# First gathers into the residual rows' space, a reload of those rows, and the edges of the second pass in its first 36 steps

## The chip, the cores and the metric

The kernel runs on one core of one Trainium2 chip. The metric is the device time of one execution in microseconds (us); smaller is better. The engines are PE (TensorE, matrix products), DVE (VectorE), ACT (ScalarE), POOL (GpSimd) and SP (SyncE); each has its own queue of instructions that it works off in order, and they meet only through semaphores. POOL issues the gathers (indirect DMAs), SP and ACT the plain DMAs.

## The reference

One layer of a graph transformer in float32: 3125 nodes (25 tiles of 128 rows) with 256 channels, 50000 edges sorted by destination. A graph attention, a linear attention over all nodes and the input are added, then a mixture of eight experts (two for each token) is added.

```python
xn = layernorm(x)
h = (xn @ W).reshape(N, 4, 64); a_src, a_dst = scores of h by head
e = leaky_relu(a_src[src] + a_dst[dst])          # 50000 edges and N self loops
e = exp(e - segment_max(e, dst)[dst])
gnn = segment_sum(e / segment_sum(e, dst)[dst] * h[src], dst) + bias
mix = normalised second-order linear attention(xn) @ Wproj.T + bproj   # 8 heads of 32
x = x + gnn + mix
y = layernorm(x); top 2 of 8 gate scores, softmax of the two
x = x + sum over the two experts of prob * (relu(y @ W1.T + b1) @ W2.T + b2)
```

## The kernel before

The program is written out by hand for each engine; the order of a queue is the order of the code.

**Start (to 224 us).** Normalised rows are projected to `h`, which is stored to DRAM as `h_d`. The scores of the edges are collected, their maxima found and the weights `wm` of the messages made. `res` (25 tiles of 256 columns) holds the residual rows, `x` plus two biases that POOL adds (L849, L852).

**Edges.** The sorted edges are cut into 440 groups of 128, and four groups make a batch (110 batches, two accumulators per batch). For a batch `gather(b)` on POOL issues four indirect DMAs (L882) that bring 128 rows of `h_d` each, 256 columns, into one of eight buffers `gb` in the arena; before it fills a buffer again it waits for `s_agg`, the sum of the batch eight before. ACT scales the rows by the weights of their edges (`scaled_messages`, L1023; half of them by DVE in the second pass, L1960), DVE makes one-hot rows (L1952), PE sums (`aggregate`, L1332), and DVE adds the sums to `acc` (`accumulate`, L1942).

**First pass (steps 3 to 28).** Each step takes one tile of nodes through the linear attention's key side and two batches of edges: 52 batches. Four batches more lie in four steps between the passes.

**Second pass (steps n = 0 to 56).** The query side goes through blocks of 512 nodes, 14 rounds r of four steps c. The last two rounds (n = 48 to 55) have 128 columns instead of 512. In a step PE makes `pair_sums` (L1531), ACT squares them (L1146), PE uses the squares of the step before (`use`, L1543) and makes one small product (`gram_products`, `half_shifts`, `denominators` at c = 0, 1, 2). DVE has `gram_terms` (L2134) and `quotients` (L2141) at c = 0 and `inverses` (a reciprocal, L2147) at c = 3. From r = 2 on `mix_out` (PE, L1500) and `add_mixed` (DVE, L2151) of one tile stand at c = 2 and c = 3. PE's next `gram_products` waits until the tiles added so far are in `res` (`s_mor`). `edges(step)` spreads the last 54 batches at EN/ED batches per step.

**Tail.** When all sums are in, DVE forms the factors `f1`, `f2`, and goes through five chunks of five tiles: scale `acc` by `f1` (L2229), add the node's own rows (`own_rows`, scaled by `f2` on DVE for the first chunk, L2228, and on POOL for the others, L905) and the residual rows (L2231, or on POOL, L909), take the statistics (L2240, L2243, L2245). ACT normalises, PE transposes (L1579) and makes gate scores (L1585), DVE takes the best two (`best`, L2204 to L2210). After the last chunk (L2253) the tokens are ranked and placed, and 56 expert tiles of 128 tokens run, the first of them with L1616.

**Weights.** SP loads 16.8 MB of expert weights over arena space that has become free, in three pieces.

Of the kernel before, what the change touches and what calls it, by code (L numbers as in the profile page):

```python
# [49 lines left out]
EN, ED = 27, 28  # L50
# [74 lines left out]
def gps_layer(nc, x, src, dst, wcat, wgt, att_src, att_dst, gbias, bqkv, wpt, bproj, temp,  # L125
# [20 lines left out]
    with ctx:  # L146
# [116 lines left out]
        gb = [view(A, RG0 + u * SB * TE * ACOL, SB * TE * ACOL, "p (k c) -> p k c", c=ACOL) for u in range(NBUF)]  # L263
# [16 lines left out]
        assert KD * NP % W1P == 0 and (RG0 - KD * NP) % W1P == 0 and (WEND - RG0) % W1P == 0  # L280
# [59 lines left out]
        bres_s = view(A, OH0 + 260, D)  # L340
        bres2 = view(A, OH0 + 516, D)
# [54 lines left out]
        early = whole + S_A - S_T  # L396

# [29 lines left out]
        s_x = [sem(f"node_rows_loaded{c}") for c in range(XC)]  # L427
        s_w = sem("projection_weights_loaded")
# [82 lines left out]
        s_hl = sem("own_rows_loaded")  # L511
# [20 lines left out]
        FX_BASE = [16 * SB * TE * len(range(u, NBT, NBUF)) for u in range(NBUF)]  # L532
# [27 lines left out]
        s_bias = sem("biases_added")  # L560
# [80 lines left out]
        resf = res[:, :, :].rearrange("p t c -> p (t c)")  # L641
# [43 lines left out]
        def _(sp):  # L685
# [91 lines left out]

            sp.wait_ge(s_hst, 16 * NT)
            for b in range(NBK):
                sp.wait_ge(s_tq, KD * (b + 1))  # L780
                sp.wait_ge(s_y, KD * (b + 1))
                for g in range(KD):
                    n = width(b) // P
                    sp.dma_start(hall[:, g, b * BW:b * BW + width(b)].rearrange("p (t c) -> p t c", t=n),
                                 ap(h_d, b * BW * D + g * P, [[D, P], [P * D, n], [1, P]])).then_inc(s_hl, 16)
# [17 lines left out]
            for c in range(LC):  # L803
# [3 lines left out]
                if c == LC - 1:  # L807
                    sp.dma_start(out[(NT - 1) * P:N, :], res[0:TAIL, NT - 1, :]).then_inc(s_res, 16)
                if c:
                    store_normalized(c - 1)  # L810
            store_normalized(LC - 1)
            load_weights(0, KD * NP, W1P)
            sp.wait_ge(s_pos, 1)
# [7 lines left out]
        def _(pool):  # L821
# [26 lines left out]
            pool.wait_ge(s_bres, 16 * 2)  # L848
            st(pool.tensor_tensor(bres_s, bres_s, bres2, ALU.add))  # L849
            for t in range(NT):  # L850
                pool.wait_ge(s_xn, t + 1)
                pool.tensor_tensor(res[:, t, :], res[:, t, :], bres_s, ALU.add).then_inc(s_bias, 1)  # L852

# [19 lines left out]
            pool.wait_ge(s_scd, 16 * 4)  # L873
            pool.wait_ge(s_sided, 7)

            def gather(b):
                u = b % NBUF
                if b >= NBUF:
                    pool.wait_ge(s_agg, SB * (b - NBUF + 1))
                for k in range(SB * TE):  # L880
                    j = b * SB * TE + k
                    pool.indirect_dma_start(gb[u][:, k, 0:D], None, h_d,  # L882
                                            bass.IndirectOffsetOnAxis(tsrc[:, j:j + 1], 0)).then_inc(s_gg[u], 16)

            pool.wait_ge(s_sh, 1)
            pool.wait_ge(s_mxd, 16)
            for u in range(2):
                idx = bass.IndirectOffsetOnAxis(gs_i[:, u:u + 1], 0)
                pool.indirect_dma_start(sl_sco[:, u].rearrange("p w c -> p (w c)"), None, scr_d, idx).then_inc(s_slg, 16)
            pool.wait_ge(s_slg, 16 * 6)  # L890
            pool.wait_ge(s_mxd, 32)
            for u in range(2):
                idx = bass.IndirectOffsetOnAxis(gs_i[:, u:u + 1], 0)
                pool.indirect_dma_start(sl_max[:, u].rearrange("p w c -> p (w c)"), None, max_d, idx).then_inc(s_slg, 16)
            pool.wait_ge(s_dpu, NL)
            for b in range(NBT):
                gather(b)


            pool.wait_ge(s_fin, 2)  # L900
            pool.wait_ge(s_hl, 16 * KD * NBK)
            for c in range(1, LC):
                for g in range(KD):
                    v = own_rows(c, g).rearrange("p t (h c) -> p t h c", c=GD)
# [1470 lines left out]
```

## Time and profile before

| what | value |
|---|---|
| time, median of 3 runs | 1343.34 us (1338.61 to 1344.3) |
| the profiled execution: its own time | 1343.36 us |
| its span in the trace | 1341.6 us |
| share of the span busy: PE, DVE, POOL, ACT | 86%, 62%, 54%, 54% |
| POOL's row gathers, line L882 | 440, first at 224.47 us, last at 802.82 us |
| chain that ended last: PE, POOL, DVE | 63%, 14%, 9% of the span |

A share of the span is an average over stages in which different engines set the pace. Times inside the execution are counted from the start of its span. The last column of a timeline row gives the idle time of the engine just before the row and what ended it.

### The profile page before, as it was taken

The page shows a single profiled execution, that of the slowest core. Times are in us where ns is not written, and L with a number is a line of the kernel's source. Part 1 is how long each engine was busy: PE and PEld are TensorE (multiplying, and loading weights), DVE is VectorE, ACT ScalarE, POOL GpSimd, SP SyncE. Part 2 cuts the span into 40 slices and gives each one's busy share as a digit, 9 for nine tenths or more (in the row PEclk, how much of TensorE's full clock was granted, in tenths as well). Part 3 has the DMA queues.
Part 4 walks back from the last instruction along what each step waited for, and adds up shares of the span by engine and source line. Part 5 has one row for each costly group of instructions (what it writes and reads, how often), then busy time and mean ns, then how long its engine had stood idle before and what let it go on. Part 6 is the DMA issues. An engine that isn't in the chain of part 4 may idle for free.

```text
span 1341.6 us, 25439 instructions
## 1 busy us (share of the span) xinstructions
PE 1156.5 (86%) x7867; PEld 836.8 (62%) x7868; DVE 827.7 (62%) x1654; ACT 722.0 (54%) x2441; POOL 729.6 (54%) x690
## 2 busy tenths in 40 slices
PE   5978845888889867999999994557999999999996
PEld 4645533555555544445444463557999999999995
DVE  7798887988899974656565667974333232333331
ACT  2700114988899985877768773422333333333331
POOL 5577312777777777777777773502333333333321
PEclk9888955899999999999999998558999999999998
DMA  7654584333333333334343434951222212212211
GB/s 222 205 172 133 188 315 166 101 95 96 97 103 104 101 105 103 103 117 118 116 118 99 118 117 196 355 182 32 41 34 36 37 30 35 39 28 36 37 19 13
DMA packets 69680, 146.32 MB, mean 109 GB/s; under 512 B 15864, under 2 KB 43852, under 8 KB 68428
## 3 DMA queue, kind: packets, MB, share of 16 engines
q0 software_dynamic: 34688, 74.47, 21.7%
q1 hardware_dynamic: 33116, 67.96, 14.4%
q10 hardware_dynamic: 1776, 2.65, 0.6%
q8 instruction: 52, 0.85, 0.3%
q14 instruction: 48, 0.39, 0.1%
HBM read 125.55 MB, written 20.41 MB: 109 GB/s over the span
## 4 chain that ended last, share of the span: by engine, by line
PE 63%; POOL 14%; DVE 9%; issue 5%; DMA 5%; ACT 2%; SPq 1%; DVEq 0%; POOLq 0%; ACTq 0%
PE ps L1627 15%; PE ps L1637 14%; POOL arena L882 13%; PE ps L1332 8%; PE ps L1531 4%; PE ps L1543 4%; PE ps L1268 4%; PE ps L1500 2%; PE ps L1237 1%; PE ps L1277 1%; ACT arena L1023 1%; DMA arena<-h_d,tables 1%; PE ps L1516 1%; PE ps L1521 1%; PE ps L1548 1%
## 5 line engine op out<-in xcount | busy, mean ns | idle before, releaser
L882 POOL DMA_INDIRECT arena<-h_d,tables x440 | 445.5, 1013 | 158.9 <-issue 128.6
L1023 ACT ACTIVATE arena<-arena 128x64 f32<-128x64 f32 x1296 | 321.4, 336 | 30.5 <-DMA arena<-h_d,tables 30.4
L1332 PE MATMUL ps<-arena 128*128 128x264 f32 x880 | 221.6, 395 | 12.3 <-DVE acc L1942 6.6
L929 POOL DMA_INDIRECT out<-acc,tables x56 | 89.7, 1602 | 253.7 <-DVE acc L2334 235.3
L1627 PE MATMUL ps<-acc 128*128 128x128 f32 x1792 | 210.6, 276 | 0.0
L1627 PEld LDWEIGHTS ps<-acc 128*128 128x128 f32 x1792 | 206.1, 193 | 0.1
L1332 PEld LDWEIGHTS ps<-arena 128*128 128x128 f32 x880 | 162.7, 192 | 66.1 <-issue 37.5
L1637 PE MATMUL ps<-arena,acc 128*128 x896 | 202.5, 379 | 0.0
L1199 ACT ACTIVATE acc<-ps,b_s 128x128 f32<-128x128 f32 x448 | 127.7, 368 | 119.6 <-PE ps L1627 119.6
L1637 PEld LDWEIGHTS ps<-arena,acc 128*128 128x128 f32 x896 | 166.2, 190 | 20.1
L2322 DVE COPY acc<-arena 128x1024 f32 x112 | 80.0, 715 | 121.7 <-PE ps L1627 121.1
L1146 ACT ACTIVATE arena<-ps 128x1024 f32<-128x1024 f32 (+1 forms) x112 | 98.3, 929 | 58.8 <-PE ps L1531 58.4
L1942 DVE TENSOR_TENSOR acc<-acc,ps 128x264 f32 x220 | 93.1, 423 | 58.6 <-PE ps L1332 45.3
L2331 DVE TENSOR_TENSOR acc<-ps,arena 128x256 f32<-128x256 f32 x56 | 23.8, 424 | 161.0 <-PE ps L1637 161.0
L1929 DVE TENSOR_TENSOR arena<-arena,ps 128x1920 f32<-128x1920 f32 x50 | 107.5, 2149 | 19.3 <-ACT ps L1058 19.3
L1190 ACT COPY acc<-ps 128x256 f32<-128x256 f32 x56 | 20.8, 372 | 170.2 <-PE ps L1616 170.2
L1349 PE MATMUL ps<-arena 128*128 128x512 f32 (+1 forms) x200 | 74.8, 519 | 27.3 <-ACT arena L1070 27.3
L858 POOL DMA_INDIRECT arena<-asr_d,arena x64 | 70.3, 1099 | 28.4 <-issue 19.2
L1349 PEld LDWEIGHTS ps<-arena 128*128 128x128 f32 x200 | 37.7, 199 | 63.4 <-issue 61.9
L1268 PE MATMUL ps<-arena 128*100 128x328 bf16 x384 | 66.1, 325 | 11.2 <-DVE arena L1871 8.3
L1952 DVE TENSOR_TENSOR arena<-iota_f,tables 128x512 f32<-128x512 f32 x110 | 75.2, 684 | 0.0
L1361 PE MATMUL ps<-arena 128*32 128x512 f32 (+1 forms) x400 | 55.0, 622 | 16.8 <-DVE arena L1929 16.6
(376 smaller groups left out, 1545.7 us busy)
## 6 DMA issues: line engine op xcount, KB each, us to landing
arena<-dl_d SPq DMA_DIRECT2D x20, 640.0 KB, 8.1
arena<-lo_d SPq DMA_DIRECT2D x16, 656.0 KB, 4.0
arena<-h_d,tables POOLq DMA_INDIRECT x440, 2.8
arena<-in_w SPq DMA_DIRECT2D x4, 1664.0 KB, 11.5
arena<-in_w SPq DMA_DIRECT2D x4, 1632.0 KB, 25.3
arena<-hi_d SPq DMA_DIRECT2D x16, 287.0 KB, 4.5
h_d<-arena SPq DMA_DIRECT2D x25, 128.0 KB, 4.3
xn_d<-acc SPq DMA_DIRECT2D x5, 640.0 KB, 4.5
```

Of the source, the lines that this page charges most:

```text
L882: pool.indirect_dma_start(gb[u][:, k, 0:D], None, h_d, bass.IndirectOffsetOnAxis(tsrc[:, j:j + 1], 0)).then_inc(s_gg[u], 16)
L929: pool.indirect_dma_start(out, bass.IndirectOffsetOnAxis(pidx[:, j:j + 1], 0), ys[j % 2], None, bounds_check=N - 1, oob_is_err=False, comp ...
L1023: ins = A_.activation(v, v, ACT.Copy, scale=wm[:, m + k, h:h + 1])
L1146: A_.activation(zsq[n % 2][:, 2 * half:2 * half + 2, 0:w], ps[:, 2 * half:2 * half + 2, 0:w], ACT.Square)\
L1199: last = A_.activation(hT[u][:, c, :], ps[:, 1 + 2 * u + n_, (c % 4) * P:(c % 4 + 1) * P], ACT.Relu, bias=b1_s[:, ds(ej * HC + c, 1)])
L1268: last = MM(ps[0:NT * GH, n % 5, 0:EF], tsp[:, s, :], lob[i // 2 % LB][:, col], start=(s == 0), stop=(s == 2))
L1332: last = MM(ps[:, 6 + s, 0:ACOL], oh[b % OB][:, m, :], gb[u][:, m, :], start=(k == 0), stop=(k == TE - 1))
L1349: last = MM(o_, xT[:, k, t * P:(t + 1) * P], wq_s[:, k, s], start=(k == 0), stop=(k == KD - 1))
L1627: last = MM(ps[:, 1 + 2 * (u % 2) + n_, c * P:(c + 1) * P], w1c[n_][:, k, c * P:(c + 1) * P], xfT[u % 2][:, k, :], start=(k == 0), stop=(k ...
L1637: last = MM(ps[:, 5 + u % 2, 0:D], hT[u % 2][:, c, :], w2_s[:, ds(e, 1), c, :].rearrange("p o n -> p (o n)"), start=(c == 0), stop=(c == H ...
L1929: V.tensor_tensor(phi[g].rearrange("p h (r i) -> p h r i", i=MD)[:, :, 1:SQ], k0, k1, ALU.mult).then_inc(s_phi, 1)
L1942: V.tensor_tensor(q, q, ps[:, 6 + s, 0:ACOL], ALU.add).then_inc(s_accd, 1)
```

## The change

The first six batches of gathers no longer go into the ring of eight buffers. They go into six buffers laid over `res`, once the normalised rows have been made from it, and are issued early: four batches before the two gathers of scores, two between those and the two of maxima, and a seventh batch, into the ring, before the wait for the local one-hots. `res` is loaded again from `x` when the first six batches are summed, and the biases are added by DVE in steps n = 1 to 6 of the second pass. The 54 batches of that pass run at three in two steps, so that they end at n = 35 (`S_X` = 36). The tail's factors and its first four chunks are placed at fixed steps behind that, with their statistics, transposes (two tiles at a time) and gate scores; POOL has no arithmetic in the tail any more. The fifth chunk's own rows are loaded into a space of their own and scaled by ACT.

```diff
-EN, ED = 27, 28
+EN, ED = 3, 2
+EB, GO = 6, 5
...
+        gb += [view(resf, u * GBW, GBW, "p (k c) -> p k c", c=ACOL) for u in range(EB)]
...
+        S_X = -(-(NBT - early) * ED // EN)
+        OWN_AT = (S_X + 2, S_X + 5, S_X + 9, S_X + 13)
+        ADD_AT = (S_X + 6, S_X + 10, S_X + 14, S_X + 18)
+        TURN_AT = tuple(S_X + 10 + 4 * c + k for c in range(3) for k in range(3))
+        BEST_AT = (S_X + 14, S_X + 18)
...
+        def buf(b):
+
+            return NBUF + b if b < EB else (b - EB + GO) % NBUF
...
+            sp.wait_ge(s_agg, SB * EB)
+            for c in range(XC - 1):
+                a, b = c * XW, (c + 1) * XW
+                sp.dma_start(res[:, a:b, :], xt[:, a:b, :]).then_inc(s_x[c], 16)
...
-            sp.wait_ge(s_mor, NT)
-            load_weights(KD * NP, RG0, W1P)
-            sp.wait_ge(s_accd, NS)
-            load_weights(RG0, WEND, W1P)
...
+            sp.wait_ge(s_accd, NS)
...
+            load_weights(RG0 + OWN, WEND, W1P)
...
+            sp.wait_ge(s_mor, NT)
+            sp.wait_ge(s_gs, PAIRS)
+            load_weights(KD * NP, RG0, W1P)
...
             def gather(b):
-                u = b % NBUF
-                if b >= NBUF:
+                u = buf(b)
+                if b >= EB + NBUF:
                     pool.wait_ge(s_agg, SB * (b - NBUF + 1))
...
+            for b in range(EB - 2):
+                gather(b)
+            pool.wait_ge(s_scd, 16 * 4)
...
+            for b in range(EB - 2, EB):
+                gather(b)
...
+            gather(EB)
             pool.wait_ge(s_dpu, NL)
-            for b in range(NBT):
+            for b in range(EB + 1, NBT):
                 gather(b)
-
-
-            pool.wait_ge(s_fin, 2)
-            pool.wait_ge(s_hl, 16 * KD * NBK)
-            for c in range(1, LC):
...
+                if n == S_X:
+                    logits2()
+                if n == S_X + 1:
+                    factors()
+                if n - 2 in ADD_AT:
+                    scales(ADD_AT.index(n - 2))
+                if n in OWN_AT:
+                    own_sums(OWN_AT.index(n))
+                if n in ADD_AT:
+                    rows2(ADD_AT.index(n))
```

On POOL, at the gathers of scores (`scr_d`) and maxima (`max_d`), the queue before reads (`local_onehots_used` is the semaphore that freed the arena space of the ring):

```order
L889 DMA acc<-scr_d,small 128x1024 [waits neighbour_values_moved,side_products_read,maxima_stored,score_rows_stored,h_rows_stored]
L889 DMA acc<-scr_d,small 128x1024
L894 DMA acc<-max_d,small 128x1280 [waits maxima_stored,slot_rows_gathered]
L894 DMA acc<-max_d,small 128x1280
L882 DMA arena<-h_d,tables 128x256 [waits local_onehots_used]
L882 DMA arena<-h_d,tables 128x256 x31
L882 DMA arena<-h_d,tables 128x256 [waits messages_summed]
L882 DMA arena<-h_d,tables 128x256 x3
```

The same place on POOL in the changed kernel:

```order
L934 DMA res<-h_d,tables 128x256 [waits normalized_tiles,side_products_read,h_rows_stored]
L934 DMA res<-h_d,tables 128x256 x15
L944 DMA acc<-scr_d,small 128x1024 [waits maxima_stored,neighbour_values_moved,score_rows_stored]
L944 DMA acc<-scr_d,small 128x1024
L934 DMA res<-h_d,tables 128x256 x8
L951 DMA acc<-max_d,small 128x1280 [waits maxima_stored,slot_rows_gathered]
L951 DMA acc<-max_d,small 128x1280
L934 DMA arena<-h_d,tables 128x256 [waits edge_scores_loaded]
L934 DMA arena<-h_d,tables 128x256 x3
L934 DMA arena<-h_d,tables 128x256 [waits local_onehots_used]
L934 DMA arena<-h_d,tables 128x256 x27
L934 DMA arena<-h_d,tables 128x256 [waits messages_summed]
```

Twenty-eight gathers now stand ahead of the wait for `local_onehots_used`, and 28 behind it ahead of the first wait for a sum (32 before).

On DVE, in steps n = 42 to 44 of the second pass, the changed kernel has (L2258 is `add_mixed`, L2254 `inverses`, L2241 and L2248 `gram_terms` and `quotients`; the rest belongs to the tail, where before no such row stood ahead of the last L2151):

```order
L2258 TENSOR_TENSOR res<-res,ps 128x256 [waits mix_projected,vector_steps]
L2327 TENSOR_TENSOR res<-res,acc 128x1280 [waits mix_added]
L2330 BN_STATS arena<-res 128x6 [waits own_messages_added]
L2330 BN_STATS arena<-res 128x6 x4
L2333 BN_AGGR small<-arena 128x2 [waits vector_steps]
L2333 BN_AGGR small<-arena 128x2 x4
L2335 TENSOR_SCALAR small<-small 128x5 [waits vector_steps]
L2254 RECIPROCAL arena<-arena 128x512 [waits denominators_in_sbuf]
L2258 TENSOR_TENSOR res<-res,ps 128x256 [waits mix_projected,vector_steps]
L2241 SCALAR_TENSOR_TENSOR arena<-ps,sk,arena 128x512 [waits denominators_summed,gram_products]
L2248 SCALAR_TENSOR_TENSOR arena<-ps,sv,arena 128x512 [waits mix_numerators]
L2341 RECIPROCAL small<-deviations 128x5 [waits deviations2_ready]
```

A chunk's residual sum and statistics have moved in between the two `add_mixed` of a round, ahead of the reciprocal.

## Rows read from the trace of the kernel before

**Rows 1.** Windows by stage: busy us of each engine (instructions), granted clock, DMA, GB/s.
```profile
524.00:807.00 283.00, 279.81 (x1486) 140.93 (x1483) 169.51 (x271) 218.41 (x605) 214.42 (x215) 0.99 0.38 112
...
922.50:1328.00 405.50, 405.50 (x2790) 380.14 (x2791) 121.49 (x220) 148.05 (x503) 139.01 (x107) 1.00 0.20 34
```

**Rows 2.** The gather line, to 300, to 500 and whole; its landing times.
```profile
L882 POOL DMA_INDIRECT arena<-h_d,tables x55: 949/953/1785, 224.5 to 299.0; - x55
...
L882 POOL DMA_INDIRECT arena<-h_d,tables x207: 949/953/1785, 224.5 to 499.3; - x104
...
L882 POOL DMA_INDIRECT arena<-h_d,tables x440: 949/953/1785, 224.5 to 802.8; - x147
...
DMA to landing us min/median/max: 2.6/2.8/4.0
```

**Rows 3.** Timeline, first pass: start, duration, engine, line, operands.
```profile
256.97 0.68 DVE L1952 TENSOR_TENSOR arena<-iota_f,tables 128x512 f32<-128x512 f32 x1
...
257.06 1.42 POOL L882 DMA_INDIRECT arena<-h_d,tables  x1 [0.30 <-issue]
```

**Rows 4.** Timeline of ACT, first pass: two step starts and a wait.
```profile
253.05 0.47 ACT L1058 COPY ps<-arena 128x384 f32<-128x384 f32 x1
...
262.85 0.47 ACT L1058 COPY ps<-arena 128x384 f32<-128x384 f32 x1
...
270.23 3.93 ACT L1023 ACTIVATE arena<-arena 128x64 f32<-128x64 f32 x16 [1.32 <-DMA arena<-h_d,tables]
```

**Rows 5.** Timeline of PE: the sum of batch 6.
```profile
271.62 1.95 PE L1332 MATMUL ps<-arena 128*128 128x264 f32 x8
```

**Rows 6.** Timeline of PE, second pass: two step starts with mix_out.
```profile
603.75 1.14 PE L1531 MATMUL ps<-arena,pairf 32*128 32x512 f32 x8
...
608.66 1.14 PE L1531 MATMUL ps<-arena,pairf 32*128 32x512 f32 x8
```

**Rows 7.** Groups by line on DVE, 524 to 807, and the reciprocal whole.
```profile
L1942 DVE TENSOR_TENSOR acc<-acc,ps 128x264 f32 x104 | 44.1, 424 | 49.0 <-PE ps L1332 38.2 <-issue 8.9 <-DVE arena L2147 1.7
...
L2151 DVE TENSOR_TENSOR res<-res,ps 128x256 f32<-128x256 f32 x22 | 9.3, 421 | 49.1 <-PE ps L1500 48.8
...
L2141 DVE SCALAR_TENSOR_TENSOR arena<-ps,sv,arena 128x512 f32<-128x512 f32 (+1 forms) x13 | 9.2, 710 | 0.0
...
L2147 DVE RECIPROCAL arena<-arena x14: 945/3344/3346, 541.0 to 815.0; 128x512 f32<-128x512 f32 x12, 128x128 f32<-128x128 f32 x2
```

**Rows 8.** The chain that ended last, 800 to 925: start, duration, what.
```profile
819.01 2.02 PE ps L1332 x8
...
827.15 3.48 DVE arena L2228 x2
...
860.06 1.50 DVE acc L2229
...
861.97 1.48 DVE res L2236 x2
...
863.47 1.74 DVE arena L2240 x5
...
867.31 1.50 DVE acc L2229
...
885.51 0.20 DVE egap L2253
...
922.49 0.69 PE ps L1616 x2
```

**Rows 9.** Timeline of POOL before its row gathers.
```profile
175.79 0.95 POOL L889 DMA_INDIRECT acc<-scr_d,small  x1 [27.47 <-DMA scr_d<-arena]
...
196.78 0.95 POOL L894 DMA_INDIRECT acc<-max_d,small  x1 [17.51 <-DMA max_d<-acc]
...
224.47 0.96 POOL L882 DMA_INDIRECT arena<-h_d,tables  x1 [25.16 <-PE ps L1411]
```

**Rows 10.** Window 175 to 200: columns as in rows 1.
```profile
175.00:200.00 25.00, 14.26 (x189) 10.51 (x189) 18.95 (x35) 4.60 (x8) 5.42 (x4) 0.59 0.82 294
```

More of the change, by code:

```diff
@@ L531, in gps_layer @@
         s_fx = s_gg
-        FX_BASE = [16 * SB * TE * len(range(u, NBT, NBUF)) for u in range(NBUF)]
+        FX_BASE = [16 * SB * TE * sum(buf(b) == u for b in range(EB, NBT)) for u in range(NBUF)]
         assert NBUF == 2 * JB
@@ L2151, in add_mixed, with residual_biases @@
                 V.tensor_tensor(res[:, m, :], res[:, m, :], ps[:, 5, 0:D], ALU.add).then_inc(s_mor, 1)
+            accv = acc[:, :].rearrange("p (t c) -> p t c", c=ACOL)
+            eden, emax = accv[:, :, D:D + GH], accv[:, :, D + GH:ACOL]
+            a_s = nas[:, :, 0:GH]
+            def residual_biases(c):
+                if c < 0:
+                    dve.wait_ge(s_bres, 32)
+                    st(V.tensor_tensor(brow[0], brow[0], brow[1], ALU.add))
+                    return
+                if c == 0:
+                    for u in range(XC):
+                        dve.wait_ge(s_x[u], 32)
+                q = slice(c * LW, (c + 1) * LW)
+                st(V.tensor_tensor(res[:, q, :], res[:, q, :], under(brow[0], LW), ALU.add))
@@ new lines, in rows2 @@
+            def rows2(c):
+                q = slice(c * LW, (c + 1) * LW)
+                dve.wait_ge(s_mor, (c + 1) * LW)
+                V.tensor_tensor(res[:, q, :], res[:, q, :], accv[:, q, 0:D], ALU.add).then_inc(s_att2, 1)
+                dve.wait_ge(s_att2, c + 1)
+                for t in range(c * LW, (c + 1) * LW):
+                    ins = V.bn_stats(stats2[:, t, :], res[:, t, :])
+                st(ins)
+                for t in range(c * LW, (c + 1) * LW):
+                    ins = V.bn_aggr(mv2[:, t, :], stats2[:, t, :])
+                st(ins)
+                V.tensor_scalar(wait_w[:, q], mv2[:, q, 1], EPS_LN, None, ALU.add).then_inc(s_var2, 1)
@@ new lines, in scales, with best @@
+            def scales(c):
+                q = slice(c * LW, (c + 1) * LW)
+                dve.wait_ge(s_sd2, c + 1)
+                st(V.reciprocal(wait_w[:, q], wait_s[:, q]))
+                V.scalar_tensor_tensor(shift2[:, q], mv2[:, q, 0], -1.0, wait_w[:, q], ALU.mult, ALU.mult).then_inc(s_shf, 1)
+            def best(c):
+                q = slice(c * LW, (c + 1) * LW)
+                dve.wait_ge(s_gs, units(c))
+                V.tensor_tensor(gsc[:, q, :], ps[:, 7 if c < 3 else c, c * LW * NE:(c + 1) * LW * NE].rearrange("p (t e) -> p t e", e=NE),
+                                under(bgb, LW), ALU.add).then_inc(s_gr, 1)
+                dve.wait_ge(s_gr, c + 1)
+                for t in range(c * LW, (c + 1) * LW):
+                    ins = V.max(top[:, t, :], gsc[:, t, :])
+                st(ins)
+                for t in range(c * LW, (c + 1) * LW):
+                    ins = V.max_index(topi[:, t, :], top[:, t, :], gsc[:, t, :])
+                st(ins)
@@ L2155, in _ @@
                 edge_batches(edges(S_A + n))
+                if n == S_X:
+                    for b in range(NBT - 2, NBT):
+                        for s in range(SB):
+                            accumulate(b, s)
                 if c == 0 and r < RQ:
@@ L2250, in _ @@
+            own_sums(LC - 1)
+            rows2(LC - 1)
+            best(LC - 3)
+            scales(LC - 1)
+            best(LC - 2)
             best(LC - 1)
```

336 lines of the change are left out of this document (191 added, 145 removed).

## The prediction

> **What bounds the kernel now.** I read the windows by stage first. From 922.5 us PE is busy in all of its 405.5 us, in the experts' products [rows 1], which the change doesn't touch. So the change is worth what it does to the moment at which the first expert starts: 922.5 us in the profiled execution, whose time of 1343.36 us is the median of the runs shown, and 1.8 us more than its span. Sums below are made against that execution.
>
> Next, the gather line. POOL issues 440 gathers between 224.5 and 802.8 us [rows 2]. The span of 76 us to 299.0 has 55 of them (54 steps, 1.380 us each), that to 499.3 has 207 (274.8/206 = 1.334), and the last 233 take (802.8 - 499.3)/233 = 1.303. The bare duration is 0.95 us, and the gap between two is 0.30; a gather that begins inside DVE's one-hot comparison (L1952, 0.68 us) takes 1.42 [rows 3]. So a gather costs 1.255 us undisturbed, and somewhat more beside DVE.
>
> Is POOL the pace? In ACT's timeline two steps of the first pass that wait for nothing are 9.80 us apart, but a step uses eight gathers, 8 x 1.38 = 11.0 us; when the ring's lead is used up, ACT waits for a gather (1.32 us at 270.23) [rows 4]. So POOL paces the first pass. In the second PE is busy 279.8 of 283 us [rows 1], with 4.91 us for a step that has `mix_out` and one batch [rows 6], while four gathers take 5.2: the two are nearly tied. The last gather starts at 802.8 and the last sum ends at 819.01 + 2.02 = 821.0.
>
> Last the chain that ended last. From 821.0 to 885.5 it is nearly all DVE, then PE from 869 on: factors, chunks, `best`; and 885.51 (L2253) to 922.49 (first expert) is 37 us of ranking and placing, which stays as it is [rows 8].
>
> **The gather stream after the change.** Before, POOL stands idle for 27.5, 17.5 and 25.2 us ahead of the scores, the maxima and the first row gather [rows 9]. Twenty-eight gathers now fit there (16, 8 and 4, or 20, 10 and 5 us). Behind the wait at 224.5 come 28 more: 224.5 + 28 x 1.38 = 263.1. The next needs the sum of batch 6, which PE ended at 271.62 + 1.95 = 273.6 [rows 5]. I keep that time, since the steps up to there ran unblocked already; so POOL waits 10.5 us, and about 0.9 for the batch behind it. Then 39 batches of the first pass at 1.36 per gather (between 1.334 and 1.38): 273.6 + 0.9 + 156 x 1.36 = 486.7. Last, 57 batches at 1.285 (between the undisturbed 1.255 and 1.303): + 228 x 1.285 = 293.0, that is 779.7. The gathers end 24 us earlier, not 28 x 1.32 = 37, because ACT's 9.8 us step, and with it the ring, doesn't let POOL run ahead. The bounds: everything undisturbed but for the 11.4 us of waits, 224.5 + 11.4 + 412 x 1.255 = 753; 1.38 in the first pass and 1.303 in the second, 787.
>
> Can PE follow at three batches in two steps? One batch more per two steps adds half of 1.95 us to a step of some 4.9, so 5.9 to 6.5 with the small products, 235 at most for 36 steps; POOL needs 1.5 x 4 x 1.285 = 7.7 us per step. POOL paces these steps, PE and DVE have room. From the last gather to its sum lie the landing (2.6 to 4.0 us [rows 2]), the scaling, the sum of 1.95 and, in that step, one wide reciprocal of 3.34 [rows 7]; I take 10 us, so the last sum stands at about 790 (821.0 before).
>
> **The last 20 steps.** No edges are left, and the chunks of the tail stand between the steps' own work. DVE's sum: five rounds with `gram_terms` and `quotients` (0.71 each) and a reciprocal (3 x 3.34 + 2 x 0.945), ten `add_mixed` at 0.42 [rows 7], together 22.7 with the small rest; four chunks of a scaling of `acc` (1.50), the own rows by `f2` and their sum (1.48 each, as L2236 x2 when POOL is silent; beside POOL's arithmetic the like took 3.48, L2228), the residual sum (1.48) and statistics (1.74 and some 1.1) [rows 8], so 8.8 each, 35; two `best` at 1.4; factors 5; the first `accumulate`s 1.8. That is 67 us. PE without edges needs about 4.9 - 1.95 = 3 us for a step, 60 in 20, and lies beside it. Each round has one or two places where DVE waits for PE (products of c = 0 behind `mix_out`), for which I take 7 us. So the second pass ends at 790 + 74 = 864; it ended at about 822 before.
>
> **The end.** Behind it stand the last `add_mixed` (about 1) and the fifth chunk. From that chunk's L2229 at 867.31 to L2253 at 885.51 were 18.2 us [rows 8], in which PE turns ten tiles of chunks 3 and 4; the same ten are left over after the change. So L2253 stands at 864 + 1 + 18.2 = 883.2, against 885.5: 2.3 us earlier. POOL's arithmetic, which stood beside DVE's chunks, is gone; ACT's 20 scalings of own rows (about 0.25 each, 5 us at n = 49, from ACT's 3.93 for 16 of their width [rows 4]) lie beside DVE's 3.7 us steps, with ACT otherwise lightly used. The 28 gathers, 3.67 MB, the reload of `res` and its biases (25 x 0.42 = 10.5 us of DVE in steps n = 1 to 6, while POOL paces) are costed at nothing, covered by POOL's pace and DVE's 113 idle us of 283 [rows 1]. The largest piece of the weights starts after the last sum, now 31 us earlier; the piece that waits for the gate scores, 6.8 MB at the 294 GB/s of [rows 10], takes 23 us and hides under the 37 us of ranking (were that cover gone, each us past it would be one us). ACT's wait for the fifth chunk's own rows holds up the squares of n = 50 behind it, but these rows are asked for at the last sum, 14 steps before. Result: 1343.36 - 2.3 = 1341.
>
> **A rule against the row.** The gather inside L1952 took 1.42 us for 0.95, and L1952 itself kept its 0.68 [rows 3]; there is one such comparison in a batch, so if each held up one of the batch's four gathers a gather would cost 1.255 + 0.47/4 = 1.37, where the last 233 took 1.303: fewer than half meet. The Trainium skill, "SBUF — State Buffer", section "Who interferes with whom", says that a DVE instruction with two SBUF inputs contends with a GpSimd instruction that reads SBUF, and whoever issues first holds the shared pair to its end while the other blocks. The row agrees for POOL. By the rule alone, with all 57 last batches at 1.37, the sum would be 19 us more, 1360; by the row it stays at 1341.
>
> **The rivals.** *Faster: the gathers run nearly undisturbed,* because the 36 steps have no chunk work and DVE waits for them more often than it works. With 1.334 in the first pass and 1.255 in the second the last gather is at 274.5 + 156 x 1.334 + 228 x 1.255 = 768.7; with all at 1.255 at 753, as above. The end moves by 11 to 27 us: 1314 to 1330, of which I price 1327, at the near end. For it: an undisturbed 1.255 in the rows. Against: no stretch had that mean. Hand-offs in the last 20 steps that need none of my 7 us end on this side too (1334).
>
> *Slower: chunk blocks and PE's steps add up instead of overlapping.* A chunk's block (4.5 or 3.9 us) stands in DVE's queue ahead of the reciprocal or `quotients` that PE's next step waits for; PE's step then begins late, DVE waits for it, and two PE steps of 3 us lie bare in each of five rounds. At most 5 x 2 x 3 = 30, less the 7 counted: +23, 1364. It decides (over 0.5%) from 9 us more, 1.8 us per round; I price it at 1355. For it: blocks are as long as a step. Against: most results are used a step or more after they are made, and PE has 14 us spare in 74.
>
> *Slower: the early gathers hold up the start.* From 175 to 200 us the DMA engines are busy 0.82 of the time at 294 GB/s [rows 10], with the loads on which the scores, and so the end of POOL's wait at 224.47, depend. If the 3.67 MB delay them by their whole time, 3.67 MB / 294 GB/s = 12.5 us, all behind moves: 1353. The Trainium skill, "DMA: Bandwidth & Descriptors", section "Queues, rings and completion order", has each DMA engine take turns between the queues that have work, packet by packet; by it, the gathers would take a share of every engine at that time. Against it: the engines are free for 4.5 us of those 25, and most of the gathers are issued earlier; the rows don't tell how much hangs on the rest.
>
> *Slower: every one-hot comparison meets a gather,* at 1.37 as worked out above, in the last 57 batches: 1360. Against it is the 1.303 of the same work [rows 2]; for it, that it comes in a denser stretch.
>
> *The edges' earlier end buys nothing,* since the DVE work only moves: this is my forecast itself; 31 us gained at the last sum are given back in the 20 steps.
>
> **How the numbers follow.** A change of 0.5% (6.7 us) is about what a measurement of this kernel can tell from none. My forecast, within that of before: 0.42 (its own range 1337 to 1349). Gathers undisturbed or hand-offs free, faster: 0.34. Blocks that add up: 0.14; a late start: 0.07; comparisons that all meet gathers: 0.03; together 0.24 slower. The range reaches from within the first rival's (1324) to the second's price (1356), leaving out about 1 in 10 on either side.
>
> **What would show it.** Right: gathers of rows from about 148 us, 28 of them before 224.5; one wait of POOL of about 10 us near 263, none long after; last gather near 780, last sum near 790; the second pass's last `add_mixed` near 865; L2253's like near 883 and the first expert near 920. Wrong: the wait for the local one-hots ending later than 228 (late start); the last gather before 770 (first rival); more than 80 us from the last sum to the last `add_mixed` (blocks), or less than 66 (free hand-offs); an expert that waits for its weights.

## The result and the profile after

The changed kernel takes 1370.64 us (median of four runs, 1360.66 to 1373.07) where the kernel before takes 1343.82: ratio 1.0191, 95% interval 1.0140 to 1.0242. It is slower by 27 us; the forecast was 1341, and the time lies above the range of 1324 to 1356.

The trace that was kept is of the execution of 1360.66 us, span 1358.8; a second trace of the same kernel (the run `again` below, 1368.91 us) is nearer to the median. Most of the 8 us between them arises at the start: POOL's wait for the local one-hots ended at 217.99 us in the one and at 224.52 in the other (224.47 before [rows 9]). Executions of one kernel spread by some 10 us here, so stretches are compared by their lengths, and times by their medians.

POOL's timeline of the changed kernel, first gathers of a stretch and ends of waits (start, duration, engine, line, operands, idle before and what ended it):

```profile
146.26 0.95 POOL L934 DMA_INDIRECT res<-h_d,tables  x1 [0.30 <-issue]
...
171.89 2.33 POOL L934 DMA_INDIRECT res<-h_d,tables  x1 [0.30 <-issue]
...
217.99 0.95 POOL L934 DMA_INDIRECT arena<-h_d,tables  x1 [18.27 <-PE ps L1494]
...
267.38 0.95 POOL L934 DMA_INDIRECT arena<-h_d,tables  x1 [11.63 <-PE ps L1415]
...
273.85 0.94 POOL L934 DMA_INDIRECT arena<-h_d,tables  x1 [1.78 <-PE ps L1415]
```

The early gathers do what they were forecast to do: they begin at 146.26 us, 28 of them stand ahead of the wait for the one-hots (18.27 us), which ends no later than before, and then POOL waits 11.63 and 1.78 us for sums (forecast 10.5 and 0.9) [rows 5, 9].

The chain that ended last in the changed kernel, from the last gather to the first expert (start, duration, what):

```profile
773.60 3.56 DMA arena<-h_d,tables
...
782.83 1.78 PE ps L1415 x8
...
795.24 1.55 DVE arena L2313 x2
...
813.73 0.42 DVE res L2258
814.15 1.41 DVE res L2327
...
815.59 1.74 DVE arena L2330 x5
...
817.92 3.36 DVE arena L2254
...
821.30 0.43 DVE res L2258
...
821.87 1.11 PE ps L1593 x2
...
886.38 0.42 DVE res L2258
...
904.79 0.20 DVE egap L2399
...
941.70 0.69 PE ps L1724 x2
```

The last gather starts at 773.60 and lands 3.56 us later; the last sum ends at 782.83 + 1.78 = 784.6 (821.0 before [rows 8]). In the second trace, in which POOL's wait ended at 224.5 us as in the forecast, these are 784.7 (start) and 795.8; the forecast was 780 and 790. Behind the second pass everything is as forecast too: 18.0 us from the last `add_mixed` to L2399 (the L2253 of before), and 36.9 from there to the first expert. Between lie the last 20 steps: from 784.6 to 886.8, 102 us, where 74 were forecast (99 in the second trace, 795.8 to 894.6). In the rows from 813.73 on one sees what the time is made of: `add_mixed`, then the chunk's residual sum (L2327) and statistics (L2330), then the reciprocal (L2254), the second `add_mixed`, and only then PE's next `gram_products` (L1593). The chain goes through DVE and back to PE in every round, in the later ones through ACT's normalising (L1232) as well.

Windows of the changed kernel: nine rounds with edges, the five rounds behind them, the experts (columns as in rows 1: the length, then the busy time of PE, of PE's weight loads, of DVE, ACT and POOL, then the granted clock, the DMA engines' share and GB/s):

```profile
499.72:781.73 282.01, 241.81 (x1158) 123.06 (x1155) 162.23 (x259) 193.37 (x578) 210.86 (x211) 0.98 0.37 107
781.73:886.80 105.07, 85.28 (x504) 44.86 (x504) 64.94 (x158) 51.65 (x101) 0.00 (x0) 0.84 0.32 113
941.70:1345.00 403.30, 403.30 (x2781) 378.05 (x2782) 120.36 (x218) 148.09 (x504) 137.42 (x107) 1.00 0.20 34
```

Two things changed against [rows 1]. While the edges run, PE is busy 241.8 of 282.0 us, where it was 279.8 of 283. In the five rounds behind them PE (85.3 of 105.1 us, at a granted clock of 0.84) and DVE (64.9) are both not full. In the experts PE is busy in all of the 403.3 us shown, as before, and waits for no weights; from the first expert to the end of the span are 417 us (419 before).

### The profile page after: what moved, and what is told of

Same layout as the page of the kernel before. It is cut to its first block, busy times and chain, and to the rows that moved or that the text cites. A ratio compares the mean times of both kernels' runs of the same rounds, so it can differ in the third digit from the quotient of the medians.

```text
span 1358.8 us, 25423 instructions
## 1 busy us (share of the span) xinstructions
PE 1173.9 (86%) x7867; PEld 838.4 (62%) x7868; DVE 829.0 (61%) x1670; ACT 724.5 (53%) x2455; POOL 685.0 (50%) x648
## 4 chain that ended last, share of the span: by engine, by line
PE 44%; POOL 23%; DVE 11%; issue 9%; ACT 7%; DMA 4%; SPq 1%; DVEq 1%; POOLq 0%; ACTq 0%
POOL arena L934 16%; PE ps L1735 15%; PE ps L1745 14%; POOL arena L910 5%; PE ps L1415 3%; ACT arena L1070 2%; ACT res L1070 2%; DMA arena<-h_d,tables 2%; DVE arena L2254 1%; PE ps L1320 1%; DVE arena L2037 1%; POOL res L934 1%; PE ps L1432 1%; PE ps L1626 1%; PE ps L1614 1%
## 5 line engine op out<-in xcount | busy, mean ns | idle before, releaser
L934 POOL DMA_INDIRECT arena<-h_d,tables x416 | 423.0, 1017 | 157.5 <-issue 120.3
L1070 ACT ACTIVATE arena<-arena 128x64 f32<-128x64 f32 x1200 | 298.0, 337 | 76.2 <-DMA arena<-h_d,tables 75.9
L1415 PE MATMUL ps<-arena 128*128 128x264 f32 x832 | 216.0, 405 | 40.6 <-ACT arena L1070 23.1
L1415 PEld LDWEIGHTS ps<-arena 128*128 128x128 f32 x832 | 155.3, 196 | 97.3 <-issue 72.1
L1745 PEld LDWEIGHTS ps<-arena,acc 128*128 128x128 f32 x896 | 166.0, 190 | 20.3
L2477 DVE TENSOR_TENSOR acc<-ps,arena 128x256 f32<-128x256 f32 x56 | 23.8, 425 | 161.4 <-PE ps L1745 155.7
L967 POOL DMA_INDIRECT acc<-xn_d,tables x28 | 27.9, 996 | 171.1 <-DVE tables L2458 162.8
L2068 DVE TENSOR_TENSOR arena<-arena 128x512 f32<-128x512 f32 x58 | 40.1, 692 | 94.1 <-DMA arena<-h_d,tables 94.1
```

The costliest lines, as they stand in the source:

```text
L934: pool.indirect_dma_start(gb[u][:, k, 0:D], None, h_d, bass.IndirectOffsetOnAxis(tsrc[:, j:j + 1], 0)).then_inc(s_ge if b < EB else s_gg[u ...
L1070: ins = A_.activation(v, v, ACT.Copy, scale=wm[:, m + k, h:h + 1])
L1415: last = MM(ps[:, 6 + s, 0:ACOL], oh[b % OB][:, m, :], gb[u][:, m, :], start=(k == 0), stop=(k == TE - 1))
L1745: last = MM(ps[:, 5 + u % 2, 0:D], hT[u % 2][:, c, :], w2_s[:, ds(e, 1), c, :].rearrange("p o n -> p (o n)"), start=(c == 0), stop=(c == H ...
```

## The experiments

What is to be settled: why the last 20 steps took 25 to 28 us more than forecast, and what each part of the change is worth. My first theory (A) was that the hand-offs between the in-order queues of DVE, ACT and PE make these steps long; the rivals were PE's own work at a low clock (C, F), and, for where the loss lies at all, that PE's idle time while the edges run is its price (D).

Times are medians with the ratio to the kernel before that was run beside them. "The 20 steps" runs from the end of the last sum to the end of the last `add_mixed` in the trace.

**The changed kernel again** (no edit).

> The changed kernel unaltered, for a second trace of it. Of its five times one (the one whose trace is read) was 1360.7 us, the other four 1370.2 to 1373.1. All theories: about 1370 again, 1.019 of before. If the trace shows 1370, the 10 us must stand at one place of it: theory A (the 20 steps without edges, whose hand-offs vary) has them between the last sum (784.6 us) and the fifth chunk (886.4); rival B (the loads of the expert weights land late) has them in the experts or just ahead of them, where PE would wait on a DMA.

1370.16 us, ratio 1.0185 (1.0137 to 1.0232); profiled 1368.91. Neither A nor B holds for the 8 us: the 20 steps took 98.8 us here and 102.2 there, and the experts wait for nothing. The difference was there by the time of POOL's first waited gather. This trace is the yardstick below. Its rounds (from one `gram_products` to the next), one with edges and the five without, which take 101.7 us together (105.1 in the first trace):

```profile
698.68:729.65 30.97, 26.78 (x131) 13.66 (x131) 17.53 (x29) 21.21 (x64) 23.65 (x24) 1.00 0.40 119
792.95:814.95 22.00, 17.41 (x91) 6.27 (x91) 15.77 (x32) 10.47 (x12) 0.00 (x0) 1.00 0.13 37
814.95:833.03 18.08, 15.68 (x82) 4.86 (x83) 13.68 (x22) 10.42 (x12) 0.00 (x0) 1.00 1.02 385
833.03:854.15 21.12, 18.19 (x98) 7.54 (x99) 14.04 (x24) 11.14 (x18) 0.00 (x0) 0.92 0.21 70
854.15:874.68 20.53, 13.25 (x113) 9.47 (x112) 12.67 (x40) 11.78 (x39) 0.00 (x0) 0.75 0.19 64
874.68:894.63 19.95, 16.72 (x124) 12.99 (x122) 8.77 (x40) 7.85 (x21) 0.00 (x0) 0.76 0.20 67
```

**The chunks behind the pass.** Factors, chunks and what belongs to them start at step 57; the loops run on to step 77.

```diff
-        OWN_AT = (S_X + 2, S_X + 5, S_X + 9, S_X + 13)
...
+        T0 = ZR + 1
+        OWN_AT = (T0 + 2, T0 + 5, T0 + 9, T0 + 13)
...
```

> The changed kernel with the factors and all chunks behind the second pass (from step 57 on), nothing between the last 20 steps. Theory A: the bare steps take three wide rounds at PE's own 16 us and two narrow ones at about 11, 70 us with the first sums, so the pass ends near 857 (886 in the changed kernel), and the chunks then take some 67 us behind it: the time rises to about 1385 to 1400. Rival C (PE at a low clock bounds the last steps whether chunks stand there or not): the pass still ends near 875 to 886, and the time rises to 1410 or more.

1386.82 us, 1.0322 (1.0291 to 1.0354). The bare rounds:

```profile
791.48:810.56 19.08, 17.21 (x92) 6.45 (x90) 7.23 (x9) 9.04 (x10) 0.00 (x0) 1.00 0.13 36
810.56:827.30 16.74, 15.44 (x84) 4.94 (x82) 5.51 (x5) 9.04 (x10) 0.00 (x0) 1.00 0.91 354
827.30:843.40 16.10, 14.80 (x84) 4.94 (x82) 5.52 (x5) 7.76 (x10) 0.00 (x0) 1.00 0.10 40
843.40:851.73 8.33, 7.11 (x83) 4.59 (x82) 2.71 (x5) 3.28 (x10) 0.00 (x0) 1.00 0.01 2
851.73:861.49 9.76, 7.96 (x80) 4.94 (x78) 3.08 (x8) 3.90 (x9) 0.00 (x0) 1.00 0.01 2
```

They take 70.0 us (19.1, 16.7, 16.1, 8.3, 9.8), the 20 steps 67.2, with PE busy 62.5 us at the full clock. So A is right here and C is wrong: PE alone needs what the forecast gave it (60 us). With chunks among them the same rounds last 101.7 us: 31.7 us of the chunks' work are not hidden, and the two narrow rounds (the last two), with 7 to 8 us of PE's work to hide behind, carry 22.4 of them.

**DVE's part of the chunks alone in the 20 steps.** Own rows, residual sum and statistics stay; scales, normalising, the scaling of own rows on ACT, transposes, gate scores and the best two go behind the pass.

```diff
-        TURN_AT = tuple(S_X + 10 + 4 * c + k for c in range(3) for k in range(3))
-        BEST_AT = (S_X + 14, S_X + 18)
...
+        T1 = ZR - 5
+        SCALE_AT = (T1 + 6, T1 + 10, T1 + 14, T1 + 18)
+        TURN_AT = tuple(T1 + 10 + 4 * c + k for c in range(3) for k in range(3))
+        BEST_AT = (T1 + 14, T1 + 18)
...
-                if n - 2 in ADD_AT:
-                    scales(ADD_AT.index(n - 2))
+                if n - 2 in SCALE_AT:
+                    scales(SCALE_AT.index(n - 2))
```

> The changed kernel with only DVE's part of the chunks left in the last 20 steps (own rows, residual sum, statistics); scales, normalising and scaling of own rows on ACT, transposes and gate scores on PE and the best two are behind the pass. Theory H1 (DVE's blocks between add_mixed and the next products lengthen the rounds): the 20 steps still take over 90 us (98.8 in the changed kernel, 67 bare). Theory H2 (the blocks on ACT and PE, which stand in the queues ahead of squares, copies and mix_out, lengthen them): the last three rounds fall from 21.1, 20.5 and 20.0 to about 18, 13 and 13, so the 20 steps take 80 to 84. The time rises either way, by what is done behind the pass, to 1375 to 1395.

1381.84 us, 1.0300 (1.0264 to 1.0336); the 20 steps 81.4 us.

```profile
793.44:815.49 22.05, 17.46 (x91) 6.32 (x91) 15.76 (x32) 10.47 (x12) 0.00 (x0) 1.00 0.13 37
815.49:833.57 18.08, 15.68 (x82) 4.86 (x83) 13.68 (x22) 9.04 (x10) 0.00 (x0) 1.00 1.00 380
833.57:851.65 18.08, 15.04 (x82) 4.85 (x83) 13.69 (x22) 7.76 (x10) 0.00 (x0) 1.00 0.14 48
851.65:865.10 13.45, 11.47 (x82) 6.83 (x83) 10.88 (x22) 3.28 (x10) 0.00 (x0) 0.62 0.00 1
865.10:877.71 12.61, 8.15 (x78) 5.01 (x78) 6.73 (x20) 4.11 (x10) 0.00 (x0) 0.97 0.01 2
```

Against the bare rounds that is 3.0, 1.3, 2.0, 5.1 and 2.8 us more, 14 in all: DVE's blocks (in the fourth round the granted clock fell to 0.62, so the 5.1 hold slower products of PE too). The other 17.4 us (0, 0, 3.0, 7.1, 7.3) came with the work on ACT and PE and with DVE's scales and best two. H2 foretold these rounds to within a microsecond, but neither part alone explains the 31.7.

**The scaling of own rows on ACT at step 42.**

```diff
-                if n == OWN_AT[-1]:
+                if n == S_X + 6:
                     own_scaled()
```

> The changed kernel with ACT's 20 scalings of the fifth chunk's own rows (4.9 us) moved from step 49 to step 42. Theory A (the length of the last 20 steps comes from hand-offs between in-order queues: in the round from 843.0 to 864.1 us PE stood still 6.8 us because ACT's squares and its copy of the denominators were queued behind 2.55 us of normalising and these 4.87 us, and PE's clock fell to half after it): that round shrinks by about 5 us and keeps part of its clock, 5 to 9 us in all, 1361 to 1365 beside 1370. Rival C (PE's own work at the half clock that it has in the narrow rounds anyway bounds them): no change, within 2 us.

1369.13 us, 1.0191 (1.0162 to 1.0219): no gain. The place that A spoke of is plain in the trace of the changed kernel, round 4 (timelines of ACT and PE):

```profile
845.72 2.55 ACT L1232 ACTIVATE acc<-res,small 128x256 f32<-128x256 f32 x5
848.18 4.87 ACT L1224 ACTIVATE arena<-arena 128x64 f32<-128x64 f32 x20
...
853.47 0.36 ACT L1204 ACTIVATE arena<-ps,nodes 128x128 f32<-128x128 f32 x1
...
853.88 2.07 PE L1583 MATMUL ps<-arena 128*128 128x256 f32 x4 [6.82 <-ACT arena L1204]
```

ACT normalises (2.55 us) and scales own rows (4.87), and only then come the squares and the copy (L1204) for which PE's `mix_out` waits 6.82 us. With the 4.87 us gone from there, round 4 fell from 20.5 to 18.1 us and round 3 from 21.1 to 19.6. But round 2, where they now stand, rose from 18.1 to 20.3, and round 5 took 23.4, at a granted clock of 0.57 (20.0 at 0.76 in the second trace of the changed kernel, 22.9 at 0.57 in the first). The five rounds take 103.4 us, between the 101.7 and 105.1 of the two traces of the changed kernel. Rounds 2, 4 and 5:

```profile
811.08:831.33 20.25, 17.95 (x82) 5.52 (x83) 13.68 (x22) 15.06 (x32) 0.00 (x0) 0.92 0.92 349
850.97:869.08 18.11, 14.25 (x113) 10.76 (x113) 12.67 (x40) 7.12 (x19) 0.00 (x0) 0.76 0.22 73
869.08:892.45 23.37, 20.93 (x123) 16.34 (x122) 8.77 (x40) 7.84 (x20) 0.00 (x0) 0.57 0.17 57
```

**The residual sum one step later,** behind both `add_mixed` of a round.

```diff
+        T0 = S_X + 1
-        ADD_AT = (S_X + 6, S_X + 10, S_X + 14, S_X + 18)
...
+        ADD_AT = (T0 + 6, T0 + 10, T0 + 14, T0 + 18)
...
```

> The changed kernel with the residual sum and statistics of each chunk one step later, behind both add_mixed of a round and not between them, and what follows from them one step later too; the own rows stay. Theory H1: in each round the next products no longer wait for 3.9 us of DVE, so the four rounds with such a block shrink by 1 to 4 us each, 5 to 12 in all, 1358 to 1365. Theory H2 (ACT's and PE's blocks): within 3 us of 1370.

1368.24 us, 1.0212 (1.0176 to 1.0249); the 20 steps 100.9 us. H1's forecast fails: taken out of the one gap, the block lengthens another. Round 3 falls from 21.1 to 16.5 us, but rounds 1 and 2 rise by 1 us each and the last takes 25.7.

**Products that fill PE's waits.** Ahead of the first `mix_out` of the last three rounds, 5, 11 and 5 products whose results nobody reads.

```diff
+                if n in FILL:
+                    pe.wait_ge(s_accd, NS)
+                    for i in range(FILL[n]):
+                        MM(ps[:, 6, :], identf[:, :], qT[:, 0, 0:BW], start=True, stop=True)
                 if n < ZR and c >= 2 and r >= KD:
                     pe.wait_ge(s_rbc, r + 1)
```

> The changed kernel with 5, 11 and 5 matrix products of 128 x 512 ahead of the first mix_out of the last three rounds (steps 46, 50, 54), into a bank that nobody reads then: PE is busy while it used to wait there for ACT's copy of the denominators. They leave out nothing. Theory F (half of the excess of the last two rounds, 20.5 and 20.0 us where the bare ones take 8.3 and 9.8, is PE's clock, granted 0.75 after the waits): the clock stays at 1.00, mix_out takes 1.06 us and not 2.08, and the last three rounds shrink by 6 to 12 us in all: 1358 to 1364. Rival G (the chain from DVE's chunk over ACT's normalising to PE and back sets these rounds at any clock): within 3 us of the changed kernel, 1367 to 1373.

1373.22 us, 1.0232 (1.0203 to 1.0260). It lies just above G's range and doesn't tell F from G, since the products overran the waits. So they were made to fit, with 2, 7 and 2:

> As the run filler, with 2, 7 and 2 products in place of 5, 11 and 5. There they took 4.5, 9.6 and 6.7 us, longer than the waits of 2.4, 6.8 and 2.1 us that they stood in, so that they held up mix_out themselves, while mix_out behind them took 1.03 us in place of 2.08. At 0.45 us each at the full clock they now take 1.8, 6.2 to 6.8 and 1.8 us and fit. Theory F (PE's clock after the waits lengthens the last three rounds): the mix_out and transposes behind them are 1 to 3 us shorter in each of the three rounds, 4 to 8 us in all, 1362 to 1366. Rival G (the chain through DVE, ACT and PE sets the rounds at any clock): within 3 us of the changed kernel's 1370.

1367.94 us, 1.0191 (1.0157 to 1.0225); the 20 steps 100.6 us. Rounds 3 to 5:

```profile
825.13:844.83 19.70, 18.45 (x103) 7.49 (x103) 14.03 (x24) 11.13 (x18) 0.00 (x0) 1.00 0.26 87
844.83:864.70 19.87, 16.71 (x127) 10.63 (x127) 12.67 (x40) 11.70 (x39) 0.00 (x0) 0.99 0.20 68
864.70:888.48 23.78, 21.51 (x127) 16.02 (x126) 8.76 (x40) 7.74 (x20) 0.00 (x0) 0.64 0.17 55
```

In rounds 3 and 4 the granted clock stays at 1.00 and 0.99, and they last 19.7 and 19.9 us where they lasted 21.1 and 20.5. So the lower clock cost 2 us in them, and a narrow round at full clock still takes 19.9 us against 8.3 bare: G, the chain. Round 5 fell to 0.64 all the same and took 23.8 us (20.0 and 22.9 in the two traces of the changed kernel, at 0.76 and 0.57). That round differs by 3 us between two executions of one kernel, the slower at the lower clock; what it takes at the full clock no run with its chunk work shows.

**The early gathers left out.** No batch goes into the space of `res`, and one, not seven, stands ahead of the wait for the one-hots.

```diff
-EB, GO = 6, 5
+EB, GO = 0, 5
```

> The changed kernel without the early gathers: no batch goes into the space of the residual rows, four gathers stand ahead of the wait for the local one-hots and 436 behind it; edges end at step 36 and the chunks stand as in the changed kernel. Gathers' theory: POOL has 24 gathers more behind the wait, 24 x 1.32 = 32 us, less the 13 us for which it waits in the changed kernel: last gather near 804, last sum near 815 (795.8 there), and the whole 19 us show in the time, 1386 to 1392. Rival (ACT or PE, not POOL, paces the edges with EN/ED at 3/2): below 1378.

1379.54 us, 1.0285 (1.0256 to 1.0314), 9.4 us slower than the changed kernel by the medians and 13 by the ratios. The 19 us were too many, and the rival's 1378 is not met either. Without the early gathers POOL has no wait for sums near 263 and issues its 436 gathers at 1.310 us each, while in the changed kernel the 384 behind the first such wait come at (784.71 - 273.90)/383 = 1.334. That ACT, busy 259 of 270 us from 230 on, sets the pace of the first pass there fits these numbers, but no run tests it.

**The edges spread further,** each with factors and chunks at the same distances behind their end: to step 44, 50 and 56.

```diff
-EN, ED = 3, 2
+EN, ED = 27, 22
```

(27, 25 and 27, 28 for the other two; the loops run on behind the pass as in `tail_behind`.)

> The changed kernel with the edges of the second pass spread to step 44 (27 batches in 22 steps) in place of 36, and factors and chunks at the same distances behind them, the last eight of their steps after the pass. Theory D (PE, which stood idle for 41.6 of 294.6 us while the edges ran at POOL's pace, is what the early end of the edges costs): PE has eight steps more to do in that time at no cost, the last sum stays near 785, 12 steps are left, and the chunks run at DVE's own 4 us per step: the first expert near 905 in place of 941, time 1330 to 1340. Rival: the chunks' serial work on DVE (67 us and its hand-offs) sets the end wherever the edges end: same as the changed kernel, 1360 to 1370.

> As edges56, with 27 batches in 25 steps, so that the edges end at step 50 and the factors and first chunks stand in the last six steps. Theory D: PE has next to no idle time left while the edges run (22.9 us of work in a round of four steps), last sum near 800, then six narrow steps among the chunks at half of what 20 steps cost: about 1333 to 1340, between edges44 (1341) and edges56. Rival: chunk work inside the pass is hidden as far as it goes, so the earlier end of the edges pays: below edges56.

> The early gathers of the change with the edges of the second pass spread over all of it as before (27 batches in 28 steps), factors and chunks behind the last step, on DVE and ACT as in the changed kernel. Theory D (the second pass is bound by PE when the edges fill it, 22.2 us per round as before): the pass starts near 505 (523 before), ends near 805 (822 before), the chunks take the 68 us that they took behind the pass in the run tail_behind, the first expert starts near 909, time 1329 to 1333. Rival (POOL paces the pass as it does with edges to step 44, last gather at 784 and last sum at 795 whatever follows): the remaining steps are none, and the time is nearly the same, 1325 to 1331; in that case the rounds last longer than PE's busy time in them. Rival E (the early gathers are worth nothing, since PE's work in the pass binds): 1340 to 1347.

1341.05 us, 0.9975 (0.9960 to 0.9990); 1323.72, 0.9869 (0.9833 to 0.9904); 1325.15, 0.9864 (0.9829 to 0.9900). A round in the middle of the pass, with edges to step 44 and to step 56:

```profile
714.69:740.02 25.33, 24.21 (x124) 12.49 (x123) 15.75 (x26) 19.25 (x57) 19.54 (x20) 1.00 0.40 120
```

```profile
682.13:704.32 22.19, 22.19 (x115) 11.05 (x114) 13.31 (x22) 17.10 (x48) 17.01 (x18) 1.00 0.42 122
```

With edges to step 36 such a round took 31.0 us, of which PE worked 26.8; to 44 it takes 25.3, of which 24.2; to 56 PE works in all of its 22.2. D is right on the cause: where POOL paces the round PE stands idle, and what it doesn't do then it does later; the rival of edges56, rounds longer than PE's busy time, is not seen. Its times were less good: 1 us too low for edges44, whose last sum came at 795.3 and first expert at 921 where it had 785 and 905; 4 us too high for edges56 and 9 for edges50. In edges50 the last sum came 13 us earlier than in edges56 (789.3 against 802.2), and what lies between it and the place of L2399 grew by 7.4 (76.6 against 69.1): with PE nearly full up to step 50, six steps among the chunks cost little. The two times can't be told apart, so edges50 lies outside D's range and doesn't show its rival either.

**The early gathers alone,** on the kernel before: buffers, order of the gathers, reload and biases as in the change; the spread of the edges and the tail, with POOL's arithmetic, as before.

```diff
 EN, ED = 27, 28
+EB, GO = 6, 5
...
+            for b in range(EB - 2):
+                gather(b)
+            pool.wait_ge(s_scd, 16 * 4)
...
+                if 1 <= n <= LC + 1:
+                    residual_biases(n - 2)
```

> The kernel before with the first part of the change alone: early gathers into the space of the residual rows, their reload, the biases on DVE. Edges over the whole second pass at 27 batches in 28 steps, the tail as before with POOL's arithmetic beside DVE. Theory D (the second pass is bound by PE, and what the early gathers bring is its earlier start): last sum near 802 as in edges56 (821 before), then the 64.5 us of the tail of before, 4.6 us less than the 69.1 of edges56: 1320 to 1325. Rival (DVE's tail without POOL's arithmetic is as good, run to run differences of some 5 us cover the rest): 1325 to 1330.

1321.77 us, 0.9852 (0.9822 to 0.9882): faster than both kernels, with the last sum at 801.1 us and L2253's like at 865.6, 64.5 later, as before. Its interval overlaps that of edges56, so the two can't be told apart.

## Why the prediction was wrong

**Where the 27 us are.** Steps from one kernel to the next, by the medians beside their own runs of before: the early gathers alone, -19.4 us; the tail without POOL's arithmetic (edges56), +1.9, which is within the noise; the edges at three batches in two steps with all chunks behind the pass (`tail_behind`), +60.6; the chunks moved in between (the changed kernel), -16.7. Together +26.4.

**The gather stream, the first expert's distance, the experts:** right within some 5 us. Last gather 773.6 and 784.7 in two traces (779.7 forecast), last sum 11 us later (10), the end 18.0 + 36.9 us (18.2 + 1, 37). The 773.6 is partly luck, from a start 6.5 us earlier than the forecast took; from the start that it took, the gathers of the second pass cost 1.304 each, not 1.285, and end 5 us late.

**"POOL paces these steps, PE and DVE have room":** right as a statement, and the first half of the loss. The second pass was bound by PE, so that work which PE doesn't do while it idles there is left for later: PE was idle 40.2 us of the nine rounds with edges. `tail_behind` and edges56 have all chunks behind the pass and differ in the spread of the edges (and by one step in where the chunks start). They differ by 61.7 us in the medians; their passes take 357.0 and 295.7 us, and PE is idle in 48.5 and 5.0 of these. The other 18 us are longer busy time of the same products. In four rounds of the first the granted clock was 0.90 to 0.95, where it was 1.00 in all of the second; that explains only a part of the 18, and the rest stays open.

**"The last 20 steps", 74 us:** the step that failed. DVE's 67 us (five rounds, chunks, factors) was right: 64.9 measured. PE's 60 us held for the steps' own products, 62.5 in the bare rounds, but it left out the chunks' gate scores (L1665) and transposes (L1650), which stand in PE's queue in the same steps. In the five rounds of the second trace (count, busy time, mean of one in ns, idle time before):

```profile
L1665 PE MATMUL ps<-arena 128*128 128x8 f32 x60 | 8.5, 265 | 1.6 <-DVE arena L2348 1.6
...
L1650 PE MATMUL ps<-identf,acc 128*128 128x128 f32 x30 | 6.7, 352 | 0.0
```

With these 15.2 us, and some products at a lower clock, PE was busy 81.3 of the 101.7 us there: PE and not DVE had the longer sum, and the 14 us that the prediction took PE to have spare were not there. "Lies beside it", with 7 us for hand-offs, was wrong too: PE stood idle 20.4 us in these rounds and DVE 101.7 - 64.9 = 36.8. In a wide round PE's own 15 to 17 us cover most of the 8 us that DVE's blocks add (1.3 to 3.0 us are left over in `dve_only`); in a narrow one PE's own 7 to 8 us cover little, and the work of DVE, ACT and PE for a chunk stands one after another in queues that each wait for the other. The rival "chunk blocks and PE's steps add up" named this, and its sign (more than 80 us) is what the traces show; but it had DVE's blocks alone, with 23 us at most over the forecast. Measured were 25 to 28 in the two traces. To these the work of ACT and PE and DVE's scales and best two gave more (17.4 us) than DVE's blocks (14); of that work the forecast had only the two `best`, at 1.4 us each, and put ACT's scalings beside DVE at nothing.

**The other rivals.** The early gathers did not hold up the start: POOL's wait ended at 218 to 225 us in all runs with them. The gathers did not run undisturbed either: in the second trace 219 of them came between 499.1 and 784.7 us, 1.304 each, as in the last 233 of before [rows 2]. At the 1.37 of a hold-up in every batch, they would have ended 14 us later, and they did not. The rule of the Trainium skill, "SBUF — State Buffer", section "Who interferes with whom", that a DVE instruction with two SBUF inputs contends with a GpSimd instruction that reads SBUF, doesn't say how often the two meet; that every comparison meets a gather was my addition.

**POOL's arithmetic taken out of the tail** was counted as a gain, from the 3.48 us of L2228 beside it [rows 8]. The pair does fall to 1.55 us without it (L2313 in the changed kernel), on which the same rule of the Trainium skill and the rows agree. But DVE then does the work that POOL did, and the tail behind the pass grew from 64.5 us (gathers_only) to 69.1 (edges56); the two tails differ in their transposes and in ACT's part as well, so how much of the 4.6 us is DVE's is not shown.

**What stays open.** How the 17.4 us that came with ACT's and PE's share of the chunks divide between normalising, transposes, gate scores, scales and the best two, and how much of the 25 to 28 us PE's missing term makes by itself: `dve_only` moves these blocks together, and moving one block at a time only moved the wait.

## What to carry to other kernels

When one engine is full in a stage, let no other engine pace it there: bringing forward the work that feeds it makes it idle now and busy later, and the earlier end is worth less than it looks. Count on every engine all the work that a change moves into a stage, not on the busiest alone. And two sums of 60 and 67 us don't lie beside each other because they are on two engines: in a loop that passes a result through each engine in every round, count the chain of one round, and ask how long the covering engine's own work is there. And try the parts of a change alone: here the first part, by itself, gave 1.5%.

## What the runs showed of the hardware

A gather that POOL issues cost 1.30 to 1.33 us on average over a pass or more in the runs for which it is worked out above (1.38 up to 299 us in the kernel before), with 0.95 of its own.

PE's granted clock is given as a share of its upper level: 1.00 is 2.4 GHz, and 0.50 is the lower level of 1.2 GHz. In the first trace of the changed kernel, read in stretches of two microseconds (columns as in rows 1):

```profile
832.00:834.00 2.00, 1.79 (x4) 1.41 (x5) 0.00 (x0) 0.15 (x1) 0.00 (x0) 0.50 0.00 0
...
850.00:852.00 2.00, 0.00 (x0) 0.00 (x0) 0.00 (x0) 2.00 (x10) 0.00 (x0) 0.50 0.00 0
860.00:862.00 2.00, 1.40 (x12) 1.31 (x12) 1.86 (x21) 0.00 (x0) 0.00 (x0) 1.00 1.03 350
866.00:868.00 2.00, 2.00 (x20) 1.06 (x19) 0.00 (x0) 1.01 (x3) 0.00 (x0) 0.50 0.03 8
```

It was at 0.50 after PE's wait of 2.4 us (829.8 to 832.2) and in and after that of 6.8 (847.1 to 853.9), and came back to 1.00 some microseconds after work had begun. But it fell once more soon after 862, and was at 0.50 from 866 to 868 with PE busy in all of that time; why, no run shows. Keeping the clock up with products that nobody reads was worth 2 us in two rounds and nothing that the time of the kernel shows.
